# Graph network: the relational stage's loads are tied to the landing of earlier accumulations

### What does this kernel compute?

```
def _L3_gnn_ref(x, edge_index, edge_type, bases, coefficients, w_self):
    out = x @ w_self.T
    weights = jnp.einsum('rb,bio->rio', coefficients, bases)   # 16 relations, 8 bases
    row, col = (edge_index[0], edge_index[1])                  # src, dst
    xc = x[col]
    msg = jnp.zeros((xc.shape[0], w_self.shape[0]), dtype=x.dtype)
    for r in range(n_rel):
        sel = (edge_type == r)[:, None]
        msg = msg + jnp.where(sel, xc @ weights[r], jnp.zeros((), x.dtype))
    out = out.at[row].add(msg)
    return out
...
x = x + _L3_gnn_ref(h, edge_index, edge_type_16, ...)
```

### What does the change do?

SyncE gets one more wait ahead of the first load of each period's burst. For group g it waits until the accumulations of group 22g/19 - 18 (rounded down) have landed, where that number is not negative: group 0 for g = 16, group 4 for g = 19, group 37 for g = 48. The number rises by one from most groups to the next, and by two in three of 19. No load, no buffer and no other wait is changed. All loads of SyncE stand in one order, so the other loads of the burst wait behind the first.

```diff
@@ -2051,6 +2051,9 @@
                                  ).then_inc(kind_in[u].sem, 16)
                 elif k == place["src"]:
                     sp.wait_ge(*equal_ready[u].before(i))
+                    landed = 22 * g // 19 - 18
+                    if landed >= 0:
+                        sp.wait_ge(*added[landed % CHAINS].done(landed // CHAINS + 1))
                     ph.stand(sp)
                     sp.dma_start(source[u][:, :], over_partitions(s["src_line"][bass.ds(g * GROUP, GROUP)])
                                  ).then_inc(source_in[u].sem, 16)
```

### What did one profiled run look like?

How to read it: one execution, slowest core, us unless ns; L and a number is a source line. 1 busy time by engine, 2 the same in 40 slices (tenths; PEclk the granted TensorE clock), 3 DMA queues, 4 the chain that set the end, 5 groups by cost and what they waited for, 6 DMA issues and landing times. The chain is left out here.

```text
span 4392.2 us, 71392 instructions
## 1 busy us (share of the span) xinstructions
PE 3586.7 (82%) x19261; PEld 2507.0 (57%) x19261; DVE 3134.6 (71%) x8009; ACT 2395.1 (55%) x5541; POOL 2893.6 (66%) x2607
## 2 busy tenths in 40 slices
PE   2999999999985888699887998875657763999990
PEld 2788778887873555455554554553436652555550
DVE  4898888999965999699993332554657632999990
ACT  2788778888864888466662222443335532444440
POOL 2777777777755888466656542776767776755555
PEclk9999999999997999899998999677779866999995
DMA  2677685555542333455546663664538634444442
GB/s 56 175 194 190 177 193 192 199 192 196 192 155 86 114 111 109 124 180 182 181 157 194 192 185 119 196 195 151 149 111 262 203 118 133 121 83 81 80 64 25
DMA packets 362498, 660.70 MB, mean 150 GB/s; under 512 B 74590, under 2 KB 138771, under 8 KB 362316
## 3 DMA queue, kind: packets, MB, share of 16 engines
q1 hardware_dynamic: 221884, 455.47, 32.5%
q0 software_dynamic: 91040, 113.47, 13.8%
q10 hardware_dynamic: 49392, 89.94, 5.5%
HBM read 301.88 MB, written 359.48 MB: 151 GB/s over the span
## 5 line engine op out<-in xcount | busy, mean ns | idle before, releaser
L1395 POOL DMA_INDIRECT sage_rows<-table,kept_src_rows x392 | 385.8, 984 | 283.9 <-issue 111.0
L1395 POOL DMA_INDIRECT gcn_rows<-table,kept_src_rows x392 | 398.7, 1017 | 160.5 <-issue 118.6
L2088 POOL DMA_INDIRECT out_x<-relational_total,relational_add_row x196 | 316.3, 1614 | 234.1 <-DMA out_x<-relational_total,relational_add_row 169.0
L714 PE MATMUL dense_bank<-dense_w_lr,dense_g_f 128*128 128x128 f32 (+1 forms) x3136 | 369.1, 276 | 12.5 <-ACT dense_g_f L785 7.5
L714 PEld LDWEIGHTS dense_bank<-dense_w_lr,dense_g_f 128*128 128x128 f32 (+1 forms) x3136 | 360.0, 193 | 14.9 <-ACT dense_g_f L785 8.5
L2151 ACT ACTIVATE relational_weighed<-relational_low,relational_coef 128x128 f32<-128x128 f32 x784 | 218.8, 376 | 201.4 <-PE relational_low L2116 201.4
L326 ACT ACTIVATE dense_h<-dense_xr,dense_norm_shift,dense_norm_scale 128x128 f32<-128x128 f32 (+1 forms) x784 | 311.2, 481 | 1.1 <-DVE dense_norm_shift L303 1.1
L1424 DVE TENSOR_TENSOR_SCAN sage_sums<-run_mask,sage_sums,sage_bank 128x512 f32<-128x512 f32 (+1 forms) x98 | 125.4, 1280 | 227.8 <-PE sage_bank L343 225.7
L911 POOL DMA_INDIRECT row_of_node<-kept_slot_rows,kept_put_rows x196 | 194.8, 994 | 107.8 <-DVE dense_rate_b L844 58.0
L280 DVE BATCH_NORM_STATS2 dense_norm_stats<-dense_xr 128x6 f32<-128x128 f32 x1176 | 241.0, 278 | 23.5 <-issue 21.8
L1145 POOL DMA_INDIRECT attend_src<-table,kept_src_ids x196 | 212.7, 1085 | 48.7 <-issue 47.2
(11 more groups left out here) (291 smaller groups left out, 10201.8 us busy)
## 6 DMA issues: line engine op xcount, KB each, us to landing
table<-dense_h SPq DMA_DIRECT2D x144, 512.0 KB
table<-dense_tab SPq DMA_DIRECT2D x144, 512.0 KB
attend_x_row<-slots_x_rows SPq DMA_DIRECT2D x98, 256.0 KB, 3.0
table<-attend_row SPq DMA_DIRECT2D x98, 256.0 KB
sage_x_f<-slots_x_f SPq DMA_DIRECT2D x98, 256.0 KB, 3.5
table<-sage_row ACTq DMA_DIRECT2D x98, 256.0 KB
slots_x_f<-sage_next_x ACTq DMA_DIRECT2D x98, 256.0 KB
gcn_own<-table SPq DMA_DIRECT2D x98, 256.0 KB, 3.1
```

Source lines behind the costliest of these rows:

```text
L714: ins = pe.matmul(bank[u][:wd, j, :], g[:, j, :wd], w_lr[:, c, side * D:(side + 1) * D], start=(c == 0), stop=(c == 1))
L1395: pl.indirect_dma_start(self.rows[u][:, t, :], None, self.table, bass.IndirectOffsetOnAxis(ap=self.idx[:, self.ph.down(i, u), t:t + 1], ax ...
L2088: pl.indirect_dma_start(out, bass.IndirectOffsetOnAxis(ap=add_row[:, n, t:t + 1], axis=0), total[n % TOTAL_RING][:, t, :], None, compute_o ...
```

### How long did it take before?

| | us |
|---|---|
| median of 3 runs | 4391.21 (4384.6 to 4397.0) |
| profiled execution, its own time | 4393.97 |
| its span | 4392.2 |
| POOL `out_x` L2088, indirect DMAs of the accumulation, x196 | 316.3 busy, 234.1 idle before |
| ... of that idle time, ended by the landing of an earlier accumulation | 169.0 |
| DVE `relational_message` L2221, x588 | 206.3 busy, 20.8 idle before |

### What happened to the run time?

The edit saved 1.1% of the run time.

| | median, us | ratio to before, 95% interval |
|---|---|---|
| before | 4392.71 | |
| after | 4343.55 (4342.74 to 4351.53) | 0.9894 [0.9876, 0.9913] |

The change makes the kernel faster by 49 us, 1.1%. The spans of the two profiled executions, 4392.2 and 4341.3 us, differ by 50.9 us.

A forecast was written before the change was run, and what follows sets the result against it. The prediction took GpSimd's serial accumulations, slowed by bursts at each landing, to bound the kernel. It summed 4391 - 39 = 4352 us and named 4354 us, range 4332 to 4390.

The forecast's parts named there:

- The adds set the end, not the arithmetic.: Kernel's end: GpSimd's serial accumulations set it; last sums still ready about 40 us before they are wanted.
- The loads fall on the landing in every period, and VectorE's pace drags the adds along.: Groups 5 to 34: bursts delay each landing, so adds take 11.76 us, near VectorE's 11.6 us, against 10.12 without loads.
- A burst that starts at a landing is through before the last add.: Held bursts: started just after a landing, with some 7 us of GpSimd issuing ahead, loads finish before the group's last add.
- the strongest way I saw to the other side: Groups 5 to 34: bursts slow first three adds, holds starve VectorE; 12.5 us an add, 22 us more, 4413 us; slower 0.08.
- The double steps put the phase right again.: SyncE's new wait: adds drift ahead of the bursts, and the wait's double steps restore the phase; no separate size.
- The holds are hidden by the loads' lead.: SyncE's loads: holds of some 5 us should be hidden by the lead the loads have.
- The size.: Groups 5 to 34: about 10.4 us an add, 0.3 us of collisions over 10.12; 29 x 1.35 = 39 us saved.

### Why was the prediction right?

The main cause: before, each period's 672 KB of loads (a burst of four on SyncE's queue, every 11.6 us) started some 4 to 7 us after the first of a group's four accumulations (an add group) and so ran beside the landing of the last one; GpSimd waits for that landing before it starts the next group, and its chain of 49 add groups sets the end of the kernel. The change puts the loads at the start of an add group, and groups 5 to 34 fell from 11.76 to 10.13 us each: 47.2 us of the 50.9 us between the two traces. With the same waits, but five small round trips (6.4 to 7.7 us in all) before each burst, so that a held one started some 5 to 7 us into a group, the adds took 11.52 us again and the kernel 4386.4 us, no faster than before (4382.4 us beside it, ratio 1.0009 [0.9993, 1.0026]). The bytes of the loads matter, and not only the place of the other engines' work: with two of the four loads cut to one partition four groups with a burst at 5.0 to 5.8 us took 10.5 us on average, against 11.9 us with full bursts.

Point by point:

- **The adds set the end, not the arithmetic.** Right. In the changed kernel the sums were evicted over 556.8 us, before over 558.0 us, and the last of them was ready at 4294 us, 31 us before GpSimd wanted it (some 40 were forecast). Nearly the whole gain is in how fast the adds follow each other.
- **The loads fall on the landing in every period, and VectorE's pace drags the adds along.** Right for this kernel. The adds alone would come round in 9.7 to 10.1 us (9.7 us in groups 40 to 47 before, when arithmetic and loads are over; 10.1 us in 22 groups that meet no burst, in seven traces: both kernels and five variants with full bursts), the bursts come every 11.6 us. The adds therefore move forward against the bursts until a burst delays a landing by about what is missing, and stay there. A kernel that put the phase right only once (SyncE waited for the landing of group g - 15, without double steps) fell back to this within three periods: 11.69 us a group, 4380.7 us, a ratio of 0.9986 [0.9969, 1.0003], which isn't clear of noise. The lock isn't unconditional: with the table rows and masks cut to one partition (288 of 672 KB left) it held for stretches of 11.5 us a group and let go for stretches of 9.7 us, 10.78 us on average and 4356.7 us in all. That load costs about what its share of the bytes would give, but only as the average of two kinds of groups.
- **A burst that starts at a landing is through before the last add.** Right. In the changed kernel one held burst had moved its 0.69 MB by 4048 us, and the last add of that group began at 4048.93 us. Over the seven traces 75 groups with a burst in their first 3 us took 9.9 us, no more than 22 without any burst (10.1 us). This was also the strongest way I saw to the other side (bursts that slow the first three adds as much as the last), and it didn't come about. The Trainium skill says, in "DMA: Bandwidth & Descriptors", section "Queues, rings and completion order", that each DMA engine goes round between the queues that have work for it, a packet at a time. The traces agree as far as they reach: the adds are on the queue q0, the loads on q1, and with full bursts that start 4 to 7 us into a group GpSimd's (POOL's) wait for the landing is 3.0 to 5.7 us, 4.3 us on average, instead of 2.6 us. That it is by sharing the DMA engines packet by packet, and not in memory, no run here shows.
- **The double steps put the phase right again.** Right, and nearly all of the gain hangs on them, as the kernel without them shows. The adds go round 22 times while the bursts go round 19 times, so three add groups in 22 must be left without a burst. The new wait held 17 bursts; after each series of them the bursts slid to between 3.3 and 4.8 us after the first add, and the next double step cut that off.
- **The holds are hidden by the loads' lead.** Right. The bursts that a double step held came 15.9 to 16.8 us after the one before instead of 11.6 us, and VectorE's wait for loads in this stage did not grow: 9.8 us for the source rows against 10.5 us before, 0.5 us for the masks against 2.1 us.
- **The size.** This is the step that was off: I added 0.3 us of collisions to the 10.12 us that the end of the trace shows, 10.4 us a group and 39 us saved; measured were 10.13 us and 47.2 us. What was mis-sized is the adds' own step. The 10.12 us were one group, 36 to 37, with arithmetic still beside it; groups 40 to 47 of the same trace took 9.71 us on average. The collisions were there (in the changed kernel two groups had a burst at 4.6 and 4.8 us and took 11.4 us on average), but its 16 groups with a burst in the first 2 us took 9.9 us and made up for them: measured from 9.71 us, all that came on top was 0.42 us a group. The time, 4343.55 us, lies 10 us below the 4354 us named.

### What carries over to other kernels?

When a serial chain of short DMA waits runs beside bursts of another queue whose period is a little longer than the chain's own step, look at where in the chain's step the bursts fall: if it is the same place each time, the chain has locked to the bursts, and its step may not be its own. Shifting the bursts to where the chain is busy issuing cost nothing here and can be done with a wait for the chain's own progress, but the wait must let the chain gain a step now and then, by the ratio of the two paces (here 22 steps to 19 bursts); a fixed distance lost the phase again within three periods. To see what the chain's own step is, look for a stretch of the trace in which the bursts are over, and take more than one step of it: here one step gave 10.12 us and the mean of eight later ones 9.71 us.

### What the hardware did that was not expected

- A semaphore that GpSimd raises after an indirect DMA in program order doesn't show that GpSimd has done that DMA's work. A count placed behind the third of four released SyncE 0.8 to 0.9 us after the start of the first, some 2.8 us before the third began; one placed behind the first released it 0.1 us before the first began. Of the signals tried here only the landing told how far the adds were.
- A round trip of SyncE with a DMA of 512 bytes into SBUF took 1.2 us in the kernel with two of them (with five, 5.1 to 6.2 us up to the last issue and 6.4 to 7.7 us up to the load behind them). I had reckoned with 4 to 5 us for two, so the delay that I wanted to build came out at half its size.
- The place where a burst ceases to matter is sharp: in the kernel with the smaller bursts (288 KB) a burst 7.4 us after the first add left the group at 11.5 us, one at 7.5 us left it at 9.6 us.
